# Transformer of four layers on one core: gates applied behind the expert products, K subtraction two places earlier, ScalarE tables loaded by hand

### What does this kernel compute?

```python
def attention(query, key, value, ...):            # layers 1 to 3
    q, k, v = query @ Wq.T + bq, key @ Wk.T + bk, value @ Wv.T + bv    # 16 heads of 8
    return softmax(q k^T * scale) v @ Wo.T + bo

def _L3_ffn_ref(x, router_w, fc1_w, fc1_b, fc2_w, fc2_b):
    logits = flat @ router_w.T
    topk_vals, topk_idx = top_k(logits, 2)
    combine = zeros((T, 8)).at[arange(T)[:, None], topk_idx].add(softmax(topk_vals, -1))
    h = gelu(einsum('td,ehd->eth', flat, fc1_w) + fc1_b[:, None, :])
    y = einsum('eth,eoh->eto', h, fc2_w) + fc2_b[:, None, :]
    return einsum('te,eto->to', combine, y)
```

### What does the change do?

Three things are changed. In attention, DVE runs `key_low` at the place of the K product itself, and the fourth chunk's place is 5 in place of 6; the DMA queue waits for the earlier stack of one more group of heads. ScalarE's function tables are loaded by explicit instructions. The last FFN no longer calls `expert_ffn` but has a body of its own: all loops are unrolled, the layer norm is inside it, weights are split expert by expert, the hidden chunk isn't multiplied by the gates (ScalarE makes its high part, DVE its low part), each expert has its own sum over 4 chunks, and DVE multiplies that sum by the gates and adds it to an accumulator. The output bias comes from a product of the gates with `b2` for each batch. `expert_ffn` stays for the layer before.

```diff
         @block.scalar
         def _(act):
+            if first:
+                act.preload_act_table(ACT.Exp)
             ln.scalar(act)
...
-        K_SLOTS = {NG - 1: {5: 0, 9: 1}, 0: {1: 2, 6: 3}}
+        K_SLOTS = {NG - 1: {5: 0, 9: 1}, 0: {1: 2, 5: 3}}
...
                 for g in range(NG):
                     rows = slice(QUAD * g, QUAD * (g + 1))
-                    if g == NG - 1 and not first:
+                    if g >= NG - 2 and not first:
...
                     if k == CH // 2 - 1 and is_step(s + 1):
                         negmax((g + 1) % 2, s + 1)
-                    if k - 2 in K_SLOTS.get(g, {}):
-                        chunk = K_SLOTS[g][k - 2]
+                    if k in K_SLOTS.get(g, {}):
+                        chunk = K_SLOTS[g][k]
                         if g < NG - 1 and is_batch(b + 1):
                             key_low(1 - par, b + 1, chunk)
...
+            act.preload_act_table(ACT.Exp)
             act.sem_inc(probs_ready, PAIRS)
...
+            act.preload_act_table(ACT.Silu)
             middle(0, 0)
...
         act.activation(work[:], val[:], ACT.Exp).then_inc(ex_ready, 1)
+        act.preload_act_table(function)
...
-        expert_ffn(nc, m, a, loaded, loads, wr, [w1], w2, HC, ACT.Gelu_apprx_tanh, b1, b2, route, val, work, gates)
...
+    NCH = E * HC
+    GROUPS = B // BG
+    L = 4
+    LOGITS_AT, GATES_AT, BIAS_AT = 2, 20, 24
...
+        @block.sync
+        def _(sp):
+            sp.dma_start(wr[:], m.d["L3_router_wT"]).then_inc(small_loaded, 16)
+            sp.dma_start(b1[:], m.d["L3_b1"]).then_inc(small_loaded, 16)
+            sp.dma_start(w1.raw, m.d["L3_fc1T"]).then_inc(w1_loaded, 16)
+            sp.dma_start(pick_raw, m.d[f"pick{E}"]).then_inc(late_loaded, 16)
+            sp.dma_start(b2[:], m.d["L3_b2"]).then_inc(late_loaded, 16)
+            sp.dma_start(w2.raw, m.d["L3_fc2T"]).then_inc(w2_loaded, 16)
...
+            def up(N):
+                i, n = divmod(N, NCH)
+                if i == 0 and n % HC == 0:
+                    pe.wait_ge(w1_lo, n // HC + 1)
+                if n == 0:
+                    pe.wait_ge(x_lo, i + 1)
+                if N >= L:
+                    pe.wait_ge(act_ready, N - L + 1)
+                three(p_up[:, N % L, 0:GT], w1.hi[:, n, :], w1.lo[:, n, :],
+                      *(x[:, group(i), :].rearrange("p b s -> p (b s)") for x in (xs.hi, xs.lo)), True, True)\
+                    .then_inc(up_psum, 1)
+
+            def down(N):
+                i, n = divmod(N, NCH)
+                k = N // HC
+                if i == 0 and n % HC == 0:
+                    pe.wait_ge(w2_lo, n // HC + 1)
+                if n % HC == 0 and k >= 2:
+                    pe.wait_ge(gated, k - 1)
+                pe.wait_ge(lo_ready, N + 1)
+                three(p_o[:, k % 2, 0:GT], w2.hi[:, n, :], w2.lo[:, n, :], h_hi[:, N % L, :], h_lo[:, N % L, :],
+                      n % HC == 0, n % HC == HC - 1).then_inc(down_done, 1)
+
+            def gate(k):
+                i, e = divmod(k, E)
+                if k > 0:
+                    pe.wait_ge(gate_copied, k)
+                nc.tensor.matmul(p_g[:, 0:GT], pick[:, e, :], gT[:, group(i), :].rearrange("g b s -> g (b s)"),
+                                 start=True, stop=True).then_inc(gate_psum, 1)
...
+            for N in range(L):
+                up(N)
+            for N in range(GROUPS * NCH):
+                i, n = divmod(N, NCH)
+                if N + L < GROUPS * NCH:
+                    up(N + L)
+                down(N)
+                if i > 0 and n == 1:
+                    turn_output(i - 1)
+                if N == LOGITS_AT - 1:
+                    turn_gates(0)
+                    pe.wait_ge(late_loaded, 32)
+                    pe.wait_ge(gT_ready, 1)
+                    pe.wait_ge(pick_ready, 1)
+                if n % HC == 2:
+                    gate(N // HC)
+                if n == GATES_AT and i < GROUPS - 1:
+                    turn_gates(i + 1)
+                if n == BIAS_AT:
+                    output_bias(i)
+            turn_output(GROUPS - 1)
...
+            def activate(N):
+                act.wait_ge(up_psum, N + 1)
+                if N == 0:
+                    act.wait_ge(pick_ready, 1)
+                if N >= L:
+                    act.wait_ge(lo_ready, N - L + 1)
+                n = N % NCH
+                act.activation(s[:, N % L, :], p_up[:, N % L, 0:GT], ACT.Gelu_apprx_tanh, bias=b1[:, n:n + 1])\
+                   .then_inc(act_ready, 1)
+
+            def high(N):
+                act.wait_ge(act_ready, N + 1)
+                if N >= L:
+                    act.wait_ge(down_done, N - L + 1)
+                act.activation(h_hi[:, N % L, :], s[:, N % L, :], ACT.Copy).then_inc(hi_ready, 1)
+
+            def gate_copy(k):
+                act.wait_ge(gate_psum, k + 1)
+                if k >= 2:
+                    act.wait_ge(gated, k - 1)
+                act.activation(g_sb[:, k % 2, :], p_g[:, 0:GT], ACT.Copy).then_inc(gate_copied, 1)
...
+            input_copy(0)
+            split_x(0)
+            act.wait_ge(w1_loaded, 16)
+            split_w1(0)
+            for i in range(1, GROUPS):
+                input_copy(i)
+            for i in range(1, GROUPS):
+                split_x(i)
+            split_w1(1)
+            act.wait_ge(late_loaded, 32)
+            act.activation(pick[:], pick_raw, ACT.Copy).then_inc(pick_ready, 1)
+            split_w1(2)
+            act.wait_ge(shifted, 1)
+            act.activation(expo[:], shifted_by[:], ACT.Exp).then_inc(ex_ready, 1)
+            act.preload_act_table(ACT.Gelu_apprx_tanh)
+            split_w2(0)
+            act.wait_ge(small_loaded, 32)
+            for N in range(GROUPS * NCH):
+                i, n = divmod(N, NCH)
+                activate(N)
+                if N > 0:
+                    high(N - 1)
+                if N == LOGITS_AT + 1:
+                    gates_copy(0)
+                if N % HC == 2 and N > HC:
+                    gate_copy(N // HC - 1)
+                if i == 0 and n % HC == 0 and 3 <= n // HC + 3 < E:
+                    split_w1(n // HC + 3)
+                if i == 0 and n % HC == 2 and n // HC + 1 < E:
+                    split_w2(n // HC + 1)
+                if n == GATES_AT + 2 and i < GROUPS - 1:
+                    gates_copy(i + 1)
+            high(GROUPS * NCH - 1)
+            gate_copy(GROUPS * E - 1)
...
+            def low(N):
+                dve.wait_ge(hi_ready, N + 1)
+                if N >= L:
+                    dve.wait_ge(down_done, N - L + 1)
+                dve.tensor_tensor(h_lo[:, N % L, :], s[:, N % L, :], h_hi[:, N % L, :], ALU.subtract)\
+                   .then_inc(lo_ready, 1)
+
+            def weigh(k):
+                i, e = divmod(k, E)
+                dve.wait_ge(down_done, HC * (k + 1))
+                dve.wait_ge(gate_copied, k + 1)
+                dve.wait_ge(summed, k)
+                if e == 0:
+                    if i > 0:
+                        dve.wait_ge(acc_psum, i)
+                    dve.tensor_tensor(accs, p_o[:, k % 2, 0:GT], g_sb[:, k % 2, :], ALU.mult).then_inc(gated, 1)
+                    dve.wait_ge(gated, k + 1)
+                    dve.sem_inc(summed, 1)
+                    return
+                dve.tensor_tensor(part[:], p_o[:, k % 2, 0:GT], g_sb[:, k % 2, :], ALU.mult).then_inc(gated, 1)
+                dve.wait_ge(gated, k + 1)
+                dve.tensor_tensor(accs, accs, part[:], ALU.add).then_inc(summed, 1)
...
+            x_low(0)
+            w_low(w1, 0, w1_hi, w1_lo)
+            for i in range(1, GROUPS):
+                x_low(i)
+            w_low(w1, 1, w1_hi, w1_lo)
+            w_low(w1, 2, w1_hi, w1_lo)
+            route()
+            w_low(w2, 0, w2_hi, w2_lo)
+            for N in range(GROUPS * NCH):
+                i, n = divmod(N, NCH)
+                low(N)
+                if i == 0 and n % HC == 0 and n // HC + 3 < E:
+                    w_low(w1, n // HC + 3, w1_hi, w1_lo)
+                if i == 0 and n % HC == 2 and n // HC + 1 < E:
+                    w_low(w2, n // HC + 1, w2_hi, w2_lo)
+                if N % HC == 2 and N > HC:
+                    weigh(N // HC - 1)
+                if n == BIAS_AT + 3:
+                    add_to_x(i, bias_psum, bias_added)
+                if i > 0 and n == 4:
+                    add_to_x(i - 1, acc_psum, acc_added)
+            weigh(GROUPS * E - 1)
+            add_to_x(GROUPS - 1, acc_psum, acc_added)
...
+        @block.gpsimd
+        def _(pool):
+            ln.gpsimd(pool)
+            pool.memset(ghl[:, :, 2 * E:].bitcast(F32), 0.0).then_inc(gates_zero, 1)
```

More of the change, by code:

```diff
@@ L1759, in topk_moe_ffn @@
         b2 = a.sb("b2", [P, D])
-        work, val, oh1, oh2, gates = (a.sb(n, [S, B, E]) for n in ("work", "val", "oh1", "oh2", "gates"))
+        pick = a.sb("pick", [P, E, P], F32R)
+        shifted_by, work, val, oh1, oh2, gates, expo = (
```

(143 more changed lines are left out.)

### What did one profiled run look like?

The page is one execution under the profiler, slowest core; times in us unless marked ns, Lnnn a source line. Parts: engine busy times, 40 slices in busy tenths (PEclk is TensorE's granted clock), DMA queues, the critical chain, the costliest instruction groups (busy, mean ns, idle before and its releaser), DMA issues. The chain is left out here.

```text
span 2936.5 us, 64354 instructions
## 1 busy us (share of the span) xinstructions
PE 2567.5 (87%) x19818; PEld 1767.6 (60%) x19818; DVE 2185.2 (74%) x4452; ACT 1616.0 (55%) x3140; POOL 829.0 (28%) x980
## 2 busy tenths in 40 slices
PE   5966799999999656999999999786999999998798
PEld 3652466666666434666666666673666666665686
DVE  4449677777777776777777777675777777776898
ACT  2421466666666432666666666333666666665443
POOL 2000222222222102222222231351222222221576
PEclk9969799999999876999999999797999999999799
DMA  5600232233233001332232232112323323322000
GB/s 158 214 29 20 64 72 65 66 81 69 52 81 71 18 1 43 83 71 62 69 80 66 55 71 51 37 31 53 70 52 81 71 55 76 71 59 71 9 0 11
DMA packets 69754, 180.31 MB, mean 61 GB/s; under 512 B 14316, under 2 KB 41312, under 8 KB 69184
## 3 DMA queue, kind: packets, MB, share of 16 engines
q1 hardware_dynamic: 69668, 179.23, 24.7%
HBM read 71.34 MB, written 0.82 MB: 25 GB/s over the span
## 5 line engine op out<-in xcount | busy, mean ns | idle before, releaser
L895 DVE TENSOR_REDUCE attn_mx<-attn_pmax 100x1 f32<-100x484 f32 (+1 forms) x2304 | 1446.8, 655 | 329.4 <-PE attn_pmax L735 299.3
L1015 ACT ACTIVATE attn_pbuf<-attn_sc 128x800 f32<-128x800 f32 x1152 | 962.4, 838 | 331.3 <-PE attn_sc L760 312.7
L735 PE MATMUL attn_pmax<-attn_T,attn_R 96*100 96x484 f32 (+1 forms) x2304 | 900.0, 425 | 13.6 <-DVE attn_mx L895 6.9
L760 PE MATMUL attn_sc<-attn_R,attn_T 100*128 100x400 f32 (+1 forms) x2304 | 672.6, 374 | 0.3
L735 PEld LDWEIGHTS attn_pmax<-attn_T,attn_R 96*100 96x100 f32 x2304 | 369.9, 167 | 332.4 <-DVE attn_mx L895 282.3
L780 PE MATMUL attn_acc<-attn_pbuf,all_vaug 128*32 128x200 f32 x9288 | 517.6, 340 | 26.5 <-issue 25.0
L780 PEld LDWEIGHTS attn_acc<-attn_pbuf,all_vaug 128*32 128x32 f32 x9288 | 241.9, 109 | 256.6 <-issue 198.2
L760 PEld LDWEIGHTS attn_sc<-attn_R,attn_T 100*128 100x128 f32 (+1 forms) x2304 | 361.7, 185 | 19.7 <-issue 10.7
L1081 POOL TENSOR_TENSOR attn_R<-attn_ms,all_mask 4x400 fp32r<-4x400 f32 x192 | 163.5, 851 | 533.2 <-ACT attn_ms L1006 533.2
L1073 POOL TENSOR_TENSOR attn_hl<-attn_qb,attn_hl 32x100 fp32r<-32x100 f32 x192 | 76.0, 396 | 779.0 <-ACT attn_hl L1000 779.0
L1006 ACT ACTIVATE attn_ms<-attn_sc 4x100 f32<-4x100 f32 x192 | 47.3, 246 | 335.1 <-PE attn_sc L760 279.2
(11 more groups left out here) (285 smaller groups left out, 3208.9 us busy)
## 6 DMA issues: line engine op xcount, KB each, us to landing
attn_T<-attn_khi SPq DMA_DIRECT2D x384, 180.5 KB, 3.7
all_cT<-in_ctxT SPq DMA_DIRECT2D x64, 722.0 KB, 4.2
attn_T<-attn_klo SPq DMA_DIRECT2D x192, 180.5 KB, 3.9
bidaf_cN<-in_ctx SPq DMA_DIRECT2D x16, 704.0 KB
ffn_w<-in_L_fc1T SPq DMA_DIRECT2D x1, 2048.0 KB, 8.3
ffn_w<-in_L_fc2T SPq DMA_DIRECT2D x1, 2048.0 KB, 12.2
ffn_bias<-in_L_bias SPq DMA_DIRECT2D x1, 1024.0 KB
all_X<-in_x SPq DMA_DIRECT2D x1, 800.0 KB
```

The costliest lines, as they stand in the source:

```text
L735: nc.tensor.matmul(pmax[0:S, k % 2, 0:MC[c]], R[0:KROWS, g, h, :], T[0:KROWS, par, g, at:at + MC[c]], start=True, stop=True).then_inc(max_ ...
L760: mm = nc.tensor.matmul(sc[0:n, 2 * (j % 2) + i, 0:GQ], T[0:SROWS, par, g, t * P:t * P + n], R[0:SROWS, g, :, :].rearrange("p h s -> p (h ...
L895: dve.tensor_reduce(mx[:, sp, h, c:c + 1], pmax[0:S, k % 2, 0:MC[c]], AX.X, ALU.max)\
L1015: act.activation(pbuf[:, place(g, j), :, :], sc[:, 2 * (j % 2):2 * (j % 2) + 2, 0:GQ], ACT.Exp)\
```

### How fast was the old version?

| what | value |
|---|---|
| time, median of three | 2937.76 us |
| profiled execution, its time and its span | 2938.47 us, 2936.5 us |
| TensorE busy, of the span | 87% |
| DVE, ScalarE, POOL busy, of the span | 74%, 55%, 28% |
| 600 to 900 us (attention): TensorE, DVE, ScalarE, POOL busy | 285.91, 234.18, 197.90, 84.73 us |
| 2700 to 2760 us (start of the last FFN): TensorE busy, granted clock | 28.53 us, 0.60 |
| 2760 to 2820 us (its loop): TensorE, DVE, ScalarE, POOL busy | 59.35, 58.47, 27.27, 46.45 us |
| last attention ends, first gate product of DVE in the last FFN begins | 2703.5 us, 2749.53 us |

### What was expected?

TensorE was taken to bound attention, and DVE the last FFN, with ScalarE its limit after the change. Gains of 30 us in attention and 26 in the FFN gave 2938 - 30 - 26 = 2882 us, range 2856 to 2908.

### Did it help?

Run time went down by 2.7%.

The kernel after takes 2860.91 us, median of four runs (2858.32 to 2863.68), against 2938.99 us in the same comparison: ratio 0.9728, 95% interval 0.9705 to 0.9751. That is 78 us less, where 56 us less was forecast; 2860.9 us lies in the range of 2856 to 2908 us, near its lower end. Both parts of the change gained, and both more than forecast. The two profiles are cut at three instructions of DVE, each at its start: the last addition of the attention output (`all_X<-all_X,attn_kv`), the first work on a hidden chunk of the last FFN, and the last addition to x.

What follows compares the result with a forecast made beforehand.

Steps and rivals of the forecast that it cites:

- the K products' wait would go: Attention: with DVE's subtraction two places earlier, TensorE's 77.1 us idle before K products, 0.71 us at a time, would end.
- The feared way to the other side: Row maxima 0.4 us later in all 192 chunks, FFN's ScalarE chain at 1.45 us a chunk: about 3005 us; slower 0.03.
- 40% of it would stay as gain, 30 us: Attention: row maxima run 0.58 us later and TensorE's row-max products wait, so 30 of 77 us is gained.
- the hand-loaded tables are worth at most 1 to 3 us: ScalarE's explicit table loads: 1 to 3 us at most, left out of the sum.
- ScalarE would limit the FFN's loop at 1.28 us a chunk: Last FFN: gelu, copy and quarter gate copy take 1.28 us a chunk against TensorE's 1.15; 9 us gained.
- the loop term: Last FFN's loop: 128 x 0.07 = 9 us gained, of which the weight splits take 7 back.
- DVE's cast as 826 ns of work: Last FFN before: DVE's 557 ns gates product and 826 ns cast make 1.36 us a chunk, overlap allowed for, times 128.
- the FFN's first chunk would come 22 us earlier: Start of last FFN: first hidden chunk ready near 2729 in place of 2749.5, counted as about 22 us gained.
- The splits inside the first group: Last FFN's first group: 12 weight splits of about 0.6 us, an estimate, take 7 us back.
- the tail would give 2 us: End of the kernel, after the last FFN's loop: about 2 us gained.

### Why was the prediction right in direction, and short by 22 us?

**The main cause.** The kernel went from 2939.0 to 2860.9 us by two gains of like size. In attention DVE's subtraction now frees the shared PSUM bank before TensorE asks for it: with the K chunks' old places put back and all else kept, the kernel took 2902.4 us, so the places are worth 41 us. The rest, some 37 us, is the last FFN: its first chunk comes 23.0 us earlier, and its loop takes 14.7 us less, since DVE no longer makes there a cast that POOL's work held up; with that cast alone moved to ScalarE in the kernel before, its loop took 20.0 us less.

**That the K products' wait would go: right.** TensorE waited 77.1 us before K products for DVE's subtraction of the chunk before; after, 0.0 us. The feared way to the other side, that ScalarE's high part would hold DVE up at the earlier places, hardly showed: DVE idled 9.2 us in all before these subtractions.

**That 40% of it would stay as gain, 30 us, one share for all chunks: too low, and the even share is wrong.** The give-back was named rightly: TensorE's row-max products wait 49.2 us for DVE's maxima where they waited 6.9. With 3.0 us more at the V products, 31.8 us of waiting went for good, close to the forecast, but the term came to 40.1 us; the K products that no longer follow a wait are also listed with 10 us less. And the chunks differ. With the fourth chunk's subtraction back at its old place the kernel took 2838.5 us, 22 us faster than with all four moved: no K product was waiting for that one, so its move only delayed maxima. With the first chunk's alone put back it took 2867.9 us, so that move is worth 7 us, with its K wait of 29.5 us traded for 26.8 us of row-max waits. The second and third, which had 47.5 us of K waits, added no row-max wait and hold the rest, about 1.28 us a batch (1.44 less 0.16). That they do is reckoned from the other runs and the traces, as no run put them back alone.

**That the hand-loaded tables are worth at most 1 to 3 us: right, and it is nothing.** Fourteen loads of 1.28 us left the loops of layers 2 and 3, and with the K chunks' old places a batch there still took 43.11 and 43.12 us, where it took 43.12 before. Each load came behind a wait of ScalarE for TensorE's scores (51.3 us in all) and held the next exponential back by 1.28 us, which ScalarE's slack took up. The figure for the instruction in the Trainium skill's page ScalarE: Activation LUTs, section What ACT_TABLE_LOAD costs, is about 1283 ns, and the trace agrees. The page adds about 1380 ns of drain to every switch; here the measurement differs and decides. Ahead of the last FFN's loop, in the kernel before, an exponential, a load and a gelu follow each other without a wait:

```profile
2737.41 0.31 ACT L1629 ACTIVATE ffn_work<-ffn_val 100x128 f32<-100x128 f32 x1 [8.44 <-DVE ffn_val L1780]
2737.74 1.28 ACT L1635 ACT_TABLE_LOAD   x1
2739.03 2.05 ACT L1635 ACTIVATE ffn_s<-ffn_p_up,ffn_b 128x400 f32<-128x400 f32 x4
```

From the end of the exponential to the start of the gelu it is 1.31 us.

**That ScalarE would limit the FFN's loop at 1.28 us a chunk: the step that failed.** The prediction added listed durations, 595 ns for the gelu, about 540 ns for the copy and a quarter of 504 ns for the copy of the gates. But ScalarE's instructions start before the one ahead has ended: gelu and copy, listed with 0.59 and 0.54 us, start 0.48 to 0.49 us apart, and with no wait between a pair takes 0.90 us. With a quarter of a gate copy ScalarE needs about 1.0 us. TensorE needs 1.09 us, and 1.30 with a gates' product: 1.14 on average, near the 1.15 that the prediction gave it, and it sets the pace. So the loop term was 14.7 us and not 2 (9 less 7; 1.36 less 1.28 times 128 would have been 10). The whole loop still averages 163.9 / 128 = 1.28 us a chunk, the figure predicted, but by luck: the first group of 32 chunks, with its weight splits and a stall for the gates, took 43.6 us and the second 39.5, where the pace alone gives 36.4. On back-to-back instructions the Trainium skill's page ScalarE: Activation LUTs, section What ACT_TABLE_LOAD costs, says that they overlap by about 93 ns; here it is 0.10 to 0.12 us, so the trace agrees nearly.

**Why the loop was slow before.** The prediction took DVE's cast as 826 ns of work. In the kernel before with that cast alone moved to ScalarE, and the gates left ahead of the down product, the kernel took 2918.8 us against 2938.4, and its loop 158.6 us in place of 178.6, the same 1.09 us between chunks as after the whole change. So the gates' new place isn't what made the loop fast; the cast's leaving is. And the cast wasn't 0.8 us of work. DVE's first one in the loop, with POOL idle, took 0.37 us, as did all 42 of this cast in the FFN of the layer before, none of which ran beside POOL; of the 131 that began beside POOL's subtraction, 128 took 0.82 to 0.85:

```profile
2750.13 0.37 DVE L1676 CAST ffn_h_hi<-ffn_t 128x400 fp32r<-128x400 f32 x1
...
2751.01 0.82 DVE L1676 CAST ffn_h_hi<-ffn_t 128x400 fp32r<-128x400 f32 x1
```

```profile
2750.58 1.03 POOL L1698 TENSOR_TENSOR ffn_h_lo<-ffn_t,ffn_h_hi 128x400 fp32r<-128x400 f32 x1 [16.22 <-DVE ffn_h_hi L1676]
2751.92 1.03 POOL L1698 TENSOR_TENSOR ffn_h_lo<-ffn_t,ffn_h_hi 128x400 fp32r<-128x400 f32 x1 [0.30 <-DVE ffn_h_hi L1676]
```

That second cast ran to 2751.83 us, and POOL's subtraction, begun at 2750.58, to 2751.61. POOL's next one needed the cast's result and began only when it had ended, so each held the other up: about 1.05 us of subtraction and 0.30 us of waiting make the 1.36 us a chunk that the prediction read as DVE's own work. How much of the gain is the collision's end, and how much the work that left DVE, no run separates. The Trainium skill's page SBUF — State Buffer, section Who interferes with whom, says that DVE and GpSimd (POOL) share a port pair, that DVE's casts in a two-port mode, and its instructions with two SBUF inputs beside a reading GpSimd, contend for it, and that whichever issues first keeps it for its whole instruction while the other is blocked. The trace agrees here, and again with a 0.29 us comparison that took 8.63 us beside an 8.82 us subtraction of POOL.

**That the FFN's first chunk would come 22 us earlier: right, at 23.0 us, and the reasons given hold for part of it.** (The forecast's own two times, 2749.5 and 2729 us, differ by 20.5.) The reasons were the late loads, the splits of whole weights and the gates' transposes ahead of the first chunk. With the waits for all loads and the whole splits put back in the new body, the first low part came 11.3 us later and the kernel took 2871.9 us, 11 us more. The other 11.7 us are read from the traces and not isolated by a run. In them 5.2 us come of the gates' transposes, which the first chunk no longer waits for; 9.1 us are a shorter routing, which the prediction didn't see: 8.3 us of it is DVE's comparison held up by POOL's split, gone because POOL no longer splits; and 2.6 us go the other way, as DVE now splits the first weights itself ahead of the routing.

**The splits inside the first group: about as forecast.** They were charged at 7 us, as 12 of about 0.6 us; they are listed with 0.62 to 0.73 us. In the first group an expert with its two splits takes 5.07 us and later one takes 4.55, and ScalarE is busy 10.00 of 10 us there (2700 to 2710 us): for these experts, and only for them, it did set the pace. The loop after is 5.3 us longer than the loop with only the cast moved, 163.9 against 158.6; it holds the splits and a 3.77 us stall of ScalarE for the gates' transposes, ahead of which TensorE was just running at a granted clock of 0.67 (2680 to 2690 us). Putting splits and waits back in front of the loop shortened it by 1.8 us only, as the stall grew to 7.60 us.

**That the tail would give 2 us: wrong.** From the last addition to x to the end it is 8.34 us before and 8.47 after.

### What carries over to other kernels?

A subtraction that releases a buffer is best placed chunk by chunk: for each, compare what waits for it with what then waits behind it, and leave it late where nobody asks soon. When work moves to another engine, take that engine's cost a piece from start to start in a stretch without waits, not from the sum of listed durations. And before a slow instruction is moved or split, look for its twin without a neighbour: a DVE instruction listed with twice its time, and ending just after one of POOL, was a collision in both places here. Moving DVE's cast gained 20 us; moving POOL's subtraction in its place wasn't tried alone.

### What did the runs show of the hardware that was not expected?

- A DVE comparison of 100 x 128 elements took 8.63 us beside an 8.82 us subtraction of 128 x 4096 on POOL, and 0.29 us otherwise; casts of 128 x 400 took 0.37 us alone and 0.82 to 0.85 us beside POOL's subtractions of 128 x 400. A product of DVE with one input in PSUM was hardly slowed: 571 ns on average with the cast moved to ScalarE, where POOL subtracted for 25.5 of 30 us (2780 to 2810 us), and 557 ns in the kernel before.
- ScalarE instructions listed with 0.53 to 0.60 us start 0.43 to 0.49 us apart where nothing is waited for.
- A switch of ScalarE's table took 1.31 us from the end of the exponential to the start of the gelu.
- Fourteen automatic table loads of 1.28 us, one in each turn of the loops of layers 2 and 3 and none in layer 1, cost nothing that a batch's time shows: 43.12 us in both layers with them, 43.11 and 43.12 us without.
